# A dense expert part whose routing is laid out chunk by chunk, with its gelu product in two banks

### Which function is being tuned?

```python
def ffn(x):                                    # 8 experts, hidden width 352, top 2
    scores = softmax(x @ router_w)
    weight, idx = top_k(scores, 2)
    h = gelu(x @ w1[e]) * (x @ v1[e])          # per expert e
    y = h @ w2[e]
    return sum(weight[k] * y[idx[k]] for k in range(2)) + bias

x = x + 0.5 * ffn(layernorm(x))
x = x + attention(layernorm(x))                # 16 heads of 8, rotary, ALiBi, softmax, projection
x = x + 0.5 * ffn(layernorm(x))
```

### What does the change do?

The loads of x come earlier, those of `w2` later. Statistics of chunks 1 and 2 are taken before the dense steps, and of chunk 3 at step 1. Transposes, logits, top-2 and ranks of each chunk stand at earlier steps, the splitting of the weights (`up_high`, `up_low`) and the additions have lists of steps of their own, and the block table is made at steps 13, 16 and 18. GpSimd adds the first bias after a load that is now counted on `ids_landed`. The gelu product alternates between banks 0 and 7. The last two down products stand behind the first block transposes. In the first block loop the attention work of images 0 and 1 stands two or three blocks later, and scores and maxima two.

```diff
@@ -91,9 +91,14 @@
+UP_HIGH = [0, 2, 5, 7, 11, 14, 17]
+UP_LOW = [1, 3, 7, 9, 13, 16, 19]
+
+
+
 def s1_early(n):
-    first = [0] * 14 + [0, 1, 2, 4, 5, 6, 8, 9, 10, 12, 13, 14, 16]
-    return range(first[n], first[n + 1]) if 14 <= n < 26 else range(0)
+    first = [0] * 16 + [0, 1, 2, 4, 5, 6, 8, 9, 10, 12, 13, 14, 16]
+    return range(first[n], first[n + 1]) if 16 <= n < 28 else range(0)
@@ -246,6 +251,8 @@
+        dense_a = [bank[0], bank[7]]
+
         def routing_bank(c):
@@ -335,15 +342,15 @@
             up_in(0)
+            x_in(1)
             sp.dma_start(ids[:, :, :], expert_ids).then_inc(ids_landed, 16)
-            sp.dma_start(hbias[:, :], ffn_bias.partition_broadcast(P)).then_inc(const_landed, 16)
-            x_in(1)
-            for k, (f, w) in enumerate(FCH):
-                sp.dma_start(wd[0:w, :, k, :], w2[:, f:f + w, :].rearrange("e p d -> p e d")).then_inc(down_landed, 16)
-            sp.dma_start(dist_t_sb, dist_t).then_inc(trig_landed, 16)
+            sp.dma_start(hbias[:, :], ffn_bias.partition_broadcast(P)).then_inc(ids_landed, 16)
             x_in(2)
...
             x_in(3)
+            sp.dma_start(dist_t_sb, dist_t).then_inc(trig_landed, 16)
+            for k, (f, w) in enumerate(FCH):
+                sp.dma_start(wd[0:w, :, k, :], w2[:, f:f + w, :].rearrange("e p d -> p e d")).then_inc(down_landed, 16)
             up_in(2)
@@ -415,13 +422,13 @@
                     sp.dma_start(qs[i][FAR + 3:FAR + 6, :, :], d_far[:, 1]).then_inc(rows_landed, 16)
-                if 8 <= n < 13:
-                    stack_level(0, (0, 0, 0, 1, 1)[n - 8], (0, 1, 2, 0, 1)[n - 8])
-                if n == 13:
+                if 10 <= n < 15:
+                    stack_level(0, (0, 0, 0, 1, 1)[n - 10], (0, 1, 2, 0, 1)[n - 10])
+                if n == 15:
                     stack_level(0, 2, 0)
-                if 17 <= n < 22:
-                    stack_level(1, (0, 0, 0, 1, 1)[n - 17], (0, 1, 2, 0, 1)[n - 17])
-                if n == 22:
+                if 20 <= n < 25:
+                    stack_level(1, (0, 0, 0, 1, 1)[n - 20], (0, 1, 2, 0, 1)[n - 20])
+                if n == 25:
                     stack_level(1, 2, 0)
@@ -597,9 +604,10 @@
                 rstd_of(0, c, 4 * c, 4)
-            pool.wait_ge(const_landed, 16 * 4)
+            pool.wait_ge(ids_landed, 32)
+            add_ffn_bias(0, 0)
+            pool.wait_ge(const_landed, 16 * 3)
             nc.gpsimd.tensor_scalar(slope8[:, :], slope8[:, :], 8.0, None, ALU.mult).then_inc(slope_done, 1)
-            add_ffn_bias(0, 0)
             pool.wait_ge(numbered, 3)
@@ -624,19 +632,19 @@
                     project_bias(0)
-                if n == 2:
+                if n == 5:
                     split_qk(0, 0)
-                if n == 4:
+                if n == 7:
                     split_qk(0, 1)
-                if n == 6:
+                if n == 9:
                     split_qk(0, 2)
-                if n == 5:
+                if n == 8:
                     project_bias(1)
-                if n == 9:
+                if n == 13:
                     split_qk(1, 0)
-                if n == 13:
+                if n == 16:
                     split_qk(1, 1)
-                if n == 15:
+                if n == 18:
                     split_qk(1, 2)
@@ -715,6 +723,8 @@
                 first, last = FIRST[r], FIRST[r] + NB[r]
+                if r == 0:
+                    act.wait_ge(dv_full, 3 * E)
                 xbT_high(r, FIRST_G[r])
@@ -733,7 +743,7 @@
             def between_blocks(n):
-                for b, ln, lev0 in ((0, 0, 7), (1, 5, 15)):
+                for b, ln, lev0 in ((0, 2, 9), (1, 8, 17)):
                     if n == ln:
@@ -744,7 +754,7 @@
                         part(b, 1)
-                if n == 28:
+                if n == 30:
                     max_high(0)
@@ -765,7 +775,7 @@
                     act.wait_ge(dhid_done, i - 1)
-                nc.scalar.activation(dgel[i % 2][0:w], bank[0][0:w, :], gelu).then_inc(dgelu_done, 1)
+                nc.scalar.activation(dgel[i % 2][0:w], dense_a[i % 2][0:w, :], gelu).then_inc(dgelu_done, 1)
@@ -817,21 +827,34 @@
             nc.scalar.activation(xd_hi, bank[7][:, :], copy).then_inc(xd_step, 1)
+
+            def ln_of(c):
+                ln_apply(0, c, 4 * c, 4, lambda t: xn1[:, t - DT, 0, 0:D])
+
+            def xT_of(c):
+                if c >= 2:
+                    act.wait_ge(lg_full[0], c - 1)
+                xT_copy(0, c, xT1[c % 2], bank[4][:, :])
+
+            ln_of(1)
             gates(0, 0, slice(0, DT))
...
                 dense_gelu(i)
-                if i % 3 == 0 and i // 3 + 1 < E:
-                    up_high(i // 3 + 1)
+                if i in UP_HIGH:
+                    up_high(UP_HIGH.index(i) + 1)
+                if i == 0:
+                    xT_of(1)
                 if i == 1:
+                    ln_of(2)
+                if i == 2:
                     act.wait_ge(idn_landed, 16)
                     nc.scalar.activation(idn_r[:, :], idn[:, :], copy).then_inc(idn_r_done, 1)
-                for c, ln in ((1, 2), (2, 4), (3, 7)):
-                    if i == ln:
-                        ln_apply(0, c, 4 * c, 4, lambda t: xn1[:, t - DT, 0, 0:D])
-                    if i == ln + 1:
-                        if c >= 2:
-                            act.wait_ge(lg_full[0], c - 1)
-                        xT_copy(0, c, xT1[c % 2], bank[4][:, :])
+                if i == 3:
+                    xT_of(2)
+                if i == 6:
+                    ln_of(3)
+                if i == 8:
+                    xT_of(3)
                 if i >= 8:
@@ -894,11 +917,14 @@
-            def route_top(r, c, lg):
+            def route_index(r, c, lg):
                 T = CHUNKS[r][0]
...
                     nc.vector.max_index(ix[:, t, :], top[:, c * T + t, :], lg[:, 8 * t:8 * t + 8]).then_inc(rt[r], 1)
+
+            def route_top(r, c):
+                T = CHUNKS[r][0]
                 dve.wait_ge(rt[r], rt_at(r, c, 2 * T))
@@ -1041,6 +1067,8 @@
                 xbT_low(r, FIRST_G[r])
+                if r == 0:
+                    dense_add(E - 1)
                 for n in range(first, last + 1):
@@ -1060,6 +1088,9 @@
             def between_blocks(n):
+                if n == 0:
+                    dve.wait_ge(dacc, DT * E)
+                    ln_stats(1, 0, 4)
                 if n == 1:
@@ -1073,7 +1104,7 @@
                     nc.vector.tensor_tensor(far_l[:, 2], far_v, far_l[:, 1], ALU.subtract).then_inc(far_step, 1)
-                for b, at in ((0, 4), (1, 11)):
+                for b, at in ((0, 6), (1, 13)):
                     if n == at:
@@ -1158,10 +1189,12 @@
             ln_stats(0, 0, 4)
-            dve.wait_ge(ids_landed, 16)
             dve.wait_ge(pool_const, 13)
...
             nc.vector.tensor_reduce(zoff[:, :], own_lo[:, :], AX.X, ALU.add).then_inc(zoff_done, 1)
+            for c in range(1, 3):
+                dve.wait_ge(xin[c], 16)
+                ln_stats(0, 4 * c, 4)
             up_low(0)
@@ -1169,38 +1202,39 @@
             gates(0, 0, 0, slice(0, DT))
-            route_top(0, 0, routing_bank(0)[0])
+            dve.wait_ge(ids_landed, 32)
+            route_index(0, 0, routing_bank(0)[0])
+            route_top(0, 0)
             for i in range(3 * E):
                 dense_hid(i)
+                if i in UP_LOW:
+                    up_low(UP_LOW.index(i) + 1)
                 if i == 0:
...
                     nc.vector.tensor_scalar(tri[:, :], dist_t_sb, 0.0, None, ALU.is_lt).then_inc(tri_done, 1)
-                if i % 3 == 1 and i // 3 + 1 < E:
-                    up_low(i // 3 + 1)
-                if i % 3 == 2 and i >= 5:
-                    dense_add(i // 3 - 1)
-                for c, st, ln in ((1, 1, 2), (2, 2, 4), (3, 4, 7)):
-                    if i == st:
-                        dve.wait_ge(xin[c], 16)
-                        ln_stats(0, 4 * c, 4)
-                    if i == ln + 2:
+                if i == 1:
+                    dve.wait_ge(xin[3], 16)
+                    ln_stats(0, 12, 4)
+                for c, again, index, hot, place in ((1, 2, 2, 3, 4), (2, 4, 5, 7, 8), (3, 8, 10, 11, 12)):
+                    if i == again:
                         copy_again(c)
-                    if i == ln + 3:
+                    if i == index:
                         route_max(0, c, routing_bank(c)[0])
-                        route_top(0, c, routing_bank(c)[0])
-                    if i == ln + 5:
+                        route_index(0, c, routing_bank(c)[0])
+                    if i == hot:
+                        route_top(0, c)
+                    if i == place:
                         route_pos(0, c, routing_bank(c)[1])
-                if 13 <= i < 16:
-                    block_table(0, i - 13)
-                if i == 16:
+                if i in (6, 9, 12, 15, 17, 20, 23):
```

(42 more changed lines are left out.)

### What does the profiler show before the change?

How to read it: one execution, slowest core, us unless ns; L and a number is a source line. 1 busy time by engine, 2 the same in 40 slices (tenths; PEclk the granted TensorE clock), 3 DMA queues, 4 the chain that set the end, 5 groups by cost and what they waited for, 6 DMA issues and landing times.

```text
span 526.4 us, 10437 instructions
## 1 busy us (share of the span) xinstructions
PE 426.4 (81%) x3335; PEld 358.9 (68%) x3335; DVE 309.7 (59%) x892; ACT 239.9 (46%) x559; POOL 227.0 (43%) x311
## 2 busy tenths in 40 slices
PE   2868998799788978698989898989773079999960
PEld 1557787598787867376867776867542069999960
DVE  2655776788756566186768686846222335655526
ACT  3534463354433453545564646544641045555530
POOL 5223779766433330332636353513314406644440
PEclk9998999699999998799999999989985569999995
DMA  8920112124220010311121211200000122222118
GB/s 217 299 32 15 53 46 87 38 69 115 78 75 27 29 55 1 82 35 50 39 65 48 61 51 33 59 25 16 22 1 22 70 60 63 62 61 67 47 36 240
DMA packets 48312, 33.52 MB, mean 64 GB/s; under 512 B 5482, under 2 KB 45642, under 8 KB 48218
## 3 DMA queue, kind: packets, MB, share of 16 engines
q1 hardware_dynamic: 43220, 22.98, 16.9%
q0 software_dynamic: 4384, 9.48, 5.4%
q10 hardware_dynamic: 656, 0.40, 0.3%
HBM read 14.92 MB, written 11.50 MB: 50 GB/s over the span
## 4 chain that ended last, share of the span: by engine, by line
PE 57%; POOL 8%; DVE 7%; issue 6%; ACT 5%; DMA 2%; ACTq 1%; SPq 1%; POOLq 0%; DVEq 0%
PE bank L1344 7%; PE bank L1422 6%; PE bank L1461 5%; PE bank L1446 5%; PE bank L1337 4%; PE bank L1328 4%; PE bank L1330 4%; PE bank L1329 4%; PE bank L1425 3%; PE bank L1426 3%; PE bank L1449 2%; PE bank L1450 2%; POOL qk_rows L615 2%; POOL xs L498 2%; DVE nm L1133 1%
## 5 line engine op out<-in xcount | busy, mean ns | idle before, releaser
L1133 DVE TENSOR_REDUCE nm<-bank 128x2 f32<-128x512 f32 x128 | 83.8, 685 | 44.2 <-PE bank L1426 42.8
L505 POOL DMA_INDIRECT yp<-scr,dest x70 | 69.2, 989 | 91.8 <-ACT scr L714 71.8
L803 ACT ACTIVATE stage<-bank 128x512 f32<-128x512 f32 x128 | 75.2, 596 | 68.5 <-PE bank L1450 67.6
L1328 PE MATMUL bank<-wu,xbT 128*128 x140 | 57.7, 412 | 3.5 <-DVE xbT L1031 2.8
L1344 PE MATMUL bank<-wd,scr 128*128 (+1 forms) x420 | 58.4, 275 | 0.7 <-ACT scr L707 0.7
L1422 PE MATMUL bank<-qk_rows 126*128 126x256 bf16 x256 | 51.3, 282 | 6.5 <-DVE nm L1133 6.4
L1039 DVE COPY scr<-bank 128x256 f32<-128x256 f32 x70 | 29.6, 423 | 44.8 <-PE bank L1337 44.6
L1344 PEld LDWEIGHTS bank<-wd,scr 128*128 128x128 f32 (+1 forms) x420 | 54.6, 191 | 1.2 <-issue 1.1
L1446 PE MATMUL bank<-qk_rows 128*128 128x256 bf16 x256 | 50.6, 280 | 2.4 <-DMA qk_rows<-wd 1.9
L1053 DVE TENSOR_TENSOR scr<-bank,scr 128x352 f32<-128x352 f32 x70 | 40.8, 583 | 12.2 <-ACT scr L725 4.8
L1449 PE MATMUL bank<-near_hi,idn_r 128*128 128x256 f32 x128 | 47.6, 372 | 0.0
(11 more groups left out here) (202 smaller groups left out, 943.3 us busy)
## 6 DMA issues: line engine op xcount, KB each, us to landing
qk_rows<-lev SPq DMA_DIRECT2D x96, 64.0 KB
scr<-xs SPq DMA_DIRECT2D x70, 64.5 KB
stage<-yp SPq DMA_DIRECT2D x8, 256.0 KB, 5.3
scr<-yp SPq DMA_DIRECT2D x6, 256.0 KB, 3.0
stage<-in_w SPq DMA_DIRECT2D x8, 176.0 KB, 3.5
stage<-in_v SPq DMA_DIRECT2D x8, 176.0 KB, 4.2
yp<-scr,dest POOLq DMA_INDIRECT x70
xres<-in_x SPq DMA_DIRECT2D x4, 256.0 KB, 5.2
```

The lines of the kernel that those rows point to most:

```text
L505: nc.gpsimd.indirect_dma_start(out=yp[r][:, :], out_offset=bass.IndirectOffsetOnAxis(ap=dest[:, n:n + 1], axis=0), in_=ysb[:, n % YS, :], ...
L803: nc.scalar.activation(probs[:, g % RING, kt, 2 * (hp % 2):2 * (hp % 2) + 2, :], psS2[(b * 16 + j) % 3][:, :].rearrange("p (h n) -> p h n" ...
L1133: nc.vector.tensor_reduce(nm[:, qt, 2 * hp:2 * hp + 2], psS1[i % 2][:, :].rearrange("p (h n) -> p h n", h=2), AX.X, ALU.max, negate=True). ...
L1328: nc.tensor.matmul(dst, hi, moving(n, a), start=True, stop=False)
```

### How fast was the old version?

| what | value |
|---|---|
| median of three runs | 530.44 us |
| the profiled execution: its own time | 528.17 us |
| the profiled execution: its span | 526.4 us |
| TensorE busy | 426.4 us, 81% of the span |
| VectorE, ScalarE, GpSimd busy | 309.7, 239.9, 227.0 us |
| mean granted TensorE clock | 0.921 |
| first up product of the dense part starts | 13.31 us |
| VectorE, first dense addition starts | 34.91 us, after 3.50 us idle for GpSimd's bias |
| GpSimd, 24 scatters of routed rows | 47.19 to 79.7 us |
| last down product of the dense part ends | 87.8 us |
| granted clock, 91 to 104 us | 0.61 |

### What was predicted before the run?

The prediction took the dense part and first block loop's start as bound by a late routing chain, then GpSimd. 530.4 - 18 = 512.4 us, adjusted for a new wait to 513, range 507 to 521.

### Did it help?

Run time went down by 4.0%.

| | before | after |
|---|---|---|
| median | 530.29 us (528.05 to 531.38, 10 runs) | 508.89 us (507.35 to 510.61, 9 runs) |
| the profiled execution: time, span | 528.17, 526.4 us | 510.20, 508.4 us |
| mean granted TensorE clock | 0.921 | 0.935 |
| last down product of the dense part ends | 87.8 us | 78.3 us |
| first hidden transpose of the block loop | 97.33 us | 80.13 us |

The change makes the kernel faster: ratio 0.9601, 95% interval 0.958 to 0.9622. In the table, the hidden transposes turn the products of the first sorted block for its down product. The last line opens attention's second pass over its scores (the first finds the row maxima); that product waits for the results of all 31 blocks, so it marks the end of the first block loop.

What follows compares the result with a forecast made beforehand.

Steps and rivals of the forecast that it cites:

- the routing chain and GpSimd behind it: Dense part and start of first block loop: a late-starting routing chain, then GpSimd, bound the kernel; first scatter about 19 us earlier.
- The copy that waits: Start of first block loop: VectorE's copy of destinations (6.70 us) doesn't end until GpSimd's clearing ends, delaying the first hidden transpose.
- 4.35 us wait for the one-hot sums of chunk 1: Dense part: TensorE stands still 4.35 us for these sums; chunk 1's position would come at step 4, near 28 us.
- The dense part: Dense steps before the first block loop: from 13.3 us they would end near 74.5, not 87.8, if no wait is left.
- The undisturbed step: Dense part: a step that nothing disturbs takes 2.30 us; twenty-four of them are 55 us.
- slow start: Start of the dense part: the slow clock there adds 1.5 us.
- new wait somewhere: Place not named: a little taken off the gain for one new wait, from 512.4 to 513 us.
- GpSimd's own times: GpSimd before and at the block loop: first scatter about 19 us earlier, clearing at 67 to 78 us, layernorm scales near 81.
- The second bank: Dense part, gelu product: takes away a wait that the undisturbed step doesn't show, and gives little.
- The rival: Block loop still waits for GpSimd, later scores and maxima delay attention two steps: 535 us; slower by over 1%, chance 0.02.
- The end of the path: The 31 blocks, attention and second block loop keep their work, so the 18 us shift should reach the end.
- the 18 us: Start of first block loop: the first hidden transpose would start near 79 us, 18 us earlier.

### Why was the prediction right, and which of its terms were off?

Predicted were 513 us, with 507 to 521; measured were 508.89.

- **Main cause, the routing chain and GpSimd behind it.** The prediction said that scatters, bias and clearing on GpSimd hold the first block loop, and that they move forward with the routing. That is what happened: first scatter 47.19 to 29.32 us, end of the clearing 96.46 to 77.55, first hidden transpose of the block loop 97.33 to 80.13. With everything of the change in place and only the first scatter held back to 47.67 us, the kernel took 527.59 us against 529.75 before: 18.7 of the 21.4 us were gone, though the dense steps ran as quickly. So the dense part that ends 9.5 us sooner brings by itself some 2 us. It is needed all the same: in the kernel before the dense part ended at 87.8 us and the first transpose of sorted rows followed at 88.77, so both had to move. The earlier routing moved both, as its ranks held up TensorE's dense steps and feed GpSimd's scatters. A kernel with early scatters and the long dense part was not run.

- **The copy that waits.** The prediction took the 6.70 us of VectorE's copy of destinations as tied to GpSimd's clearing. The copy takes 0.16 us in the kernel after, where the clearing is over (it ends at 77.55, the copy starts at 77.62). In the kernel with the late scatter it took 6.35, and handing it to ScalarE (0.20 us) brought the first hidden transpose from 97.06 to 94.97 us. Most of the wait lay ahead of it: in both kernels with the late scatter the sorted rows reached TensorE only at about 88.5 us. What the copy cost in the kernel before was not measured by itself. The Trainium skill, page "SBUF — State Buffer", section "Who interferes with whom", says that a VectorE instruction in a two-port mode and a GpSimd instruction exclude each other, the first to start keeping the other out. The trace fits that, though it doesn't show the mode of the copy: it ended at 97.25 us, right behind GpSimd's last fill (97.22).

- **Where the routing chain lost its time.** Here a step of the prediction was incomplete. It put TensorE's 4.35 us wait for the one-hot sums of chunk 1, and the late first scatter, to routing steps that stand late. About a third of the shift came from an order on VectorE instead: the first addition of dense results waited until 34.9 us for GpSimd's bias, and the top-2 of chunk 1 was queued behind it, at 35.95. With the additions one step later and nothing else changed in the kernel before, the top-2 came at 31.43, the ranks at 33.30 instead of 37.72 us, the first scatter at 40.00, and the kernel took 523.73 us against 528.89. The first second-pass score product, which waits for the whole block loop, moved 18.1 us. Of these 6.6 go to this order (185.93 to 179.37), 10.5 to the earlier routing steps (178.34 with the routing steps of before, 167.80 with all of the change), and 1.0 to loads, bank, attention's places and the rest together. Each is a difference of single profiled executions, which differ by about 1 us in when TensorE's quicker pace begins. Whether the 10.5 us need the earlier loads too was not separated.

- **A slow stretch that went with the wait.** The prediction names the 4.35 us wait and not what came behind it. Before the change TensorE ran from 37.7 to 43.5 us at a granted clock of 0.50, the lower of its two levels, with matmuls 0.43 us apart instead of 0.23. After, the wait before these ranks is 0.66 us, and the granted clock is 1.00 from 24 to 52 us. At the start of the block loop it is alike: 0.50 from 93.4 to 101 us before, with 3.71 us of idle time in it, and 1.00 from 78 to 104 us after. What these stretches cost was not measured alone; they are part of the shift.

- **The dense part.** It was to end at 74.5 us and ended at 78.3, from a start at 13.3 as forecast. The undisturbed step was right (2.30 taken, 2.28 measured). Mis-sized were the slow start, and the waits: matmuls of an up product stood 0.43 us apart until 18.6 us, against 0.23 afterwards, for about twelve of them, or 2.4 us where 1.5 were taken. The prediction called this the slow clock; the profile gives a granted clock of 1.00 for this stretch, so only the spacing shows it. 0.66 us were lost before the ranks of chunk 1, where the conversion of the indices took 1.26 us instead of 0.17 beside GpSimd's first bias addition (25.00 to 26.64), and 1.36 at 67.51. These make up some 3 of the 3.8 us. The last wait is the "new wait somewhere" for which the forecast was moved from 512.4 to 513: the last step of the block table now meets GpSimd's other bias additions. VectorE and GpSimd after:

```profile
63.48 3.03 DVE L980 TENSOR_TENSOR tab_r<-qk_rows,ig 1x39 int32<-1x39 f32 x1
```

```profile
62.69 3.77 POOL L567 TENSOR_TENSOR xres<-xres,hbias 128x512 f32<-128x512 f32 x3
```

Before, beside scatters, that instruction took 0.19 us. The 3.8 us of error hardly showed, and that was luck in part: the hidden transpose was forecast at 79, 4.5 us behind the end of the dense part, and came at 80.13, only 1.8 us behind it. The transposes of the first block now stand ahead of the last two down products (76.03 us), and ScalarE and VectorE work on them while TensorE ends the dense part.

- **GpSimd's own times** were right: clearing forecast at 67 to 78 us, measured 67.00 to 77.55; first scatter at 28, measured 29.32; layernorm scales at 81, measured 82.7.

- **The second bank** was to give little: with one bank for the gelu product the kernel took 509.03 us, against 508.89.

- **The rival**, a loop that still waits for GpSimd while attention is held up by its later places (535 us), didn't come. Attention's work put back to its places of before gave 507.78 us (507.45 to 511.61), the same within the spread.

- **The end of the path.** The shift was to reach the end whole, and did, as far as this can be read: 340.5 us from the first second-pass score product to the end before, 340.6 after, and 337.5 to 340.6 in the six kernels of the experiments. For the profiled executions the 18 us were read rightly: they differ by 18.0. By the medians they are some 3 us short (21.4, and 20.0 to 22.3 by the interval of the ratio). The execution profiled before (528.17) lay 2.1 us below its median and the one after (510.20) 1.3 us above; no trace shows where in the kernel this difference arises.

### What carries over to other kernels?

When an engine other than the busiest (here GpSimd) ends a long serial chain just before the next stage, follow that chain back to what starts it. Here two chains met at the start of the block loop, 88.77 and 87.8 us, and the gain of some 20 us came from moving both; with GpSimd's held where it was, the shorter dense part was worth some 2 us. Look in each in-order queue for a waiting instruction that has no hurry standing ahead of one that has: moving the additions one step later was about a third of the shift (6.6 of 18.1 us). And put long GpSimd work where VectorE has only instructions that ran beside it at their usual time.

### What did the runs show of the hardware?

VectorE's copy of 128x3 numbers didn't slip in between two of GpSimd's fills. Before the change it started at 90.55 us and ended at 97.25, across fills of some 1.76 us each (10.54 / 6), right after the last of them ended at 97.22. In the kernel with the late scatter it was the same (90.46 to 96.81, fills until 96.79), and so with the additions one step later (6.70 us) and with the routing steps of before (6.48 us). The Trainium skill's page "SBUF — State Buffer", section "Who interferes with whom", has the lock held for one instruction. By that the copy would have been let through after 2 us at most, an estimate from the 1.76 us of one fill. Here a small copy beside a row of back-to-back fills waited for the last one.

In these traces the kind of VectorE instruction decided. Products with one input in PSUM ran at 0.69 us beside the clearing, as without it. The split of weights, both inputs in SBUF, took 0.87 us beside the clearing (67.38 us, after) and 0.88 elsewhere. But an instruction with both inputs in SBUF, 1x39 numbers, took 3.03 us instead of 0.19 beside GpSimd's three bias additions, which read SBUF (63.48 to 66.51, the additions until 66.46). The same section of the Trainium skill's page "SBUF — State Buffer" says that two SBUF inputs collide with GpSimd instructions that read SBUF and not with those that only write it; these rows agree.

A conversion of 128x8 numbers, with one input, took 1.26 us instead of 0.17 and ended at 26.66 us, with GpSimd's first bias addition (until 26.64):

```profile
25.40 1.26 DVE L929 CAST ixf<-ix 128x8 f32<-128x8 uint32 x1
```
